# Two conditioned attention layers on one core: the first thirteen steps of every engine put in a new order

## Chip, cores and metric

One core of a Trainium2 chip runs the whole program in one launch. The metric is device time in microseconds (us), the median of three runs. The profile is of one execution.

## What is computed

The input `x` has 16 sequences of 256 tokens with 256 features. Two layers follow each other. In each, and for each sequence:

```
xn = layernorm(x) * w + b
q, k, v = xn @ Wq + bq, xn @ Wk + bk (+ mask), (xn @ Wv + bv) * mask
q = softmax(q over the features of a head);  k = softmax(k over the tokens)
att = k^T v per head;  y = q att            # layer 0: 8 heads, layer 1: 16
scale, shift = split(silu(cond) @ W_emb + b_emb)     # per sequence: "film"
h = layernorm(y) * w2 + b2, then * (1 + scale) + shift
x = x + silu(h) @ W_out + b_out
```

## The kernel before, in words

The work is cut into 32 items: item j is sequence j of layer 0 for j below 16, and sequence j-16 of layer 1 above. An item is 128 partitions by two token tiles by 256 features; there are two buffers of everything (even and odd items). Matrix products run as three fp16 products of a high and a low half (`w_hi`, `w_lo`, `zt_hi`, `zt_lo`), summed in PSUM.

Each engine has its own instruction stream, written out by hand: `first_steps()`, a loop over `step(s)`, and `last_steps()`. Engines wait for each other by semaphores alone, and each works strictly in its own order, so an instruction that waits holds up all that stands behind it. SyncE (SP) issues the loads of the start, the DMA transposes of z and g, the mask rows and the film rows; ScalarE's queue (ACTq) issues the loads of x and of the later weights.

The way of an item through the engines, with lines of the kernel before:

- VectorE (DVE): statistics of x (`x_statistics` L1028, `x_aggregate` L1039); GpSimd (POOL): variance with epsilon `x_ve` (L741) and `x_rstd` by a power (L750); DVE: `x_shift` (L1049); ScalarE (ACT): z (L483) and `z_hi` (L495); DVE: `z_lo` (L1058); SP: transposes to `zt_hi`, `zt_lo` (L293, L301).
- TensorE (PE): `project_k` (L1523, 12 matmuls of 128x256), `project_qv` in two halves of 6 (L1543), transposes of exp(k) and exp(q) (L1561, L1619), `attend` (L1638), `attention_out` (L1666), and `project_out` (L1574).
- DVE: `k_shift` (L1070), `q_maximum`, `q_shift` (L1105, L1115), `att_scale`, `y_divide` (L1169), statistics of y, `y_variance` (L1201), `y_offset` (L1210), `gate`, `g_low`, `residual` (L1250).
- POOL: `y_power` (L759), `normalise_y` (`y_z`, L784), `film_scale` (`h_half`, L217), `film_shift` (`h`, L222), `add_out_bias` (adds the output bias to x, L815) and `k_scaled_heads` (`k_mask`, L772).

At the start the weights of a layer are made: PE forms rows from the raw weights and the layernorm's offset (`k_weight_rows` L1438 and L1440, `qv_weight_rows` L1454); DVE adds the bias row of q and v to the second (`qv_bias_row`, L964), scales the weights and adds the rows (L944); ACT rounds to `w_hi` (L449, L456); DVE makes `w_lo` by a subtraction (L957 for k, L977 for q and v). Only then can `project_k(0)` and `project_qv(0)` run. The film values of layer 0 come from `film_products` (L1475), `film_part_sums` (L1492), `film_columns` on DVE, `turn_film` on PE, a copy on ACT and a store on SP; each item then loads its row back (`film_ab`, L271).

In the repeating part a step takes one item through every stage, each stage some items behind the one before it.

## Time and profile before

| what | value |
|---|---|
| median of 3 runs | 293.02 us (292.11 to 293.97) |
| span of the profiled execution | 290.9 us |
| median less the span | 2.1 us |
| mean granted TensorE clock | 0.987 |
| busy: PE, DVE, POOL, ACT | 259.5, 261.8, 222.5, 217.9 us |
| DMA | 43.59 MB, mean 150 GB/s |

The span runs from the first to the last instruction; the profile does not give the device time of the profiled execution by itself, so what lies around the span is taken as the 2.1 us by which the median exceeds it. All times inside the trace count from the span's start. "k1" below is short for `project_k` of item 1 on PE, and so on.

### The profile page before, as it was taken

Reading aid. Unit: us, or ns where it says so; the run is one execution under the profiler, and the core shown is the slowest. Engines: PE = TensorE matmul, PEld = TensorE weight load, DVE = VectorE, ACT = ScalarE, POOL = GpSimd, SP = SyncE. Lnnn points to the kernel's source line nnn. Section 1 sums busy time; section 2 is a strip of 40 time slices with the busy share of each in tenths; the row PEclk is TensorE's granted clock in tenths of the full one; section 3 lists DMA queues with packets and bytes.
Section 4 is the critical chain, followed back from the end, with each engine's and each line's share of the span. In section 5 each row is a group of like instructions: output and inputs, shape, how many; then the busy total and the mean of one; then the engine's idle time right before and its main releaser. Section 6 shows DMA issues by size and latency. Waiting matters only on the chain.

```text
span 290.9 us, 8968 instructions
## 1 busy us (share of the span) xinstructions
PE 259.5 (89%) x2746; PEld 186.0 (64%) x2746; DVE 261.8 (90%) x868; ACT 217.9 (75%) x497; POOL 222.5 (76%) x298
## 2 busy tenths in 40 slices
PE   0629979997999999999999999999999999999545
PEld 0315656664767676876667777777777777776433
DVE  4695768799999999999999999999999999889981
ACT  2654975786898778886799998999999999687230
POOL 2162956798999999999999989999999888574310
PEclk9998999999999999999999999999999999999997
DMA  6696695769698586666446876685955599795667
GB/s 209 178 230 127 173 261 103 168 144 220 149 214 156 126 114 114 116 112 128 108 110 125 130 122 114 122 135 130 121 125 125 136 165 166 141 195 139 159 147 235
DMA packets 91342, 43.59 MB, mean 150 GB/s; under 512 B 72032, under 2 KB 85408, under 8 KB 91296
## 3 DMA queue, kind: packets, MB, share of 16 engines
q1 hardware_dynamic: 84320, 34.90, 62.7%
q10 hardware_dynamic: 6976, 8.13, 9.5%
q8 instruction: 22, 0.36, 0.6%
q14 instruction: 24, 0.20, 0.3%
HBM read 21.94 MB, written 4.29 MB: 90 GB/s over the span
## 4 chain that ended last, share of the span: by engine, by line
PE 53%; POOL 21%; issue 13%; DVE 5%; DMA 4%; SPq 1%; ACT 1%; POOLq 0%; DVEq 0%; ACTq 0%
PE ps_qv L1543 20%; PE ps_k L1523 9%; PE ps_eo L1574 8%; PE ps_y L1666 6%; POOL x_all L815 4%; POOL y_z L784 4%; PE ps_eq L1619 3%; PE ps_eo L1561 3%; PE ps_eq L1638 3%; POOL y_rstd L759 3%; POOL x_rstd L750 2%; POOL x_ve L741 2%; POOL h_half L217 2%; POOL k_mask L772 1%; POOL h L222 1%
## 5 line engine op out<-in xcount | busy, mean ns | idle before, releaser
L1543 PE MATMUL ps_qv<-w_hi,zt_hi 128*128 128x512 f16 x128 | 49.0, 383 | 0.2 <-DVE q_sub L1115 0.2
L1543 PE MATMUL ps_qv<-w_lo,zt_hi 128*128 128x512 f16 x128 | 48.8, 381 | 0.0
L1543 PE MATMUL ps_qv<-w_hi,zt_lo 128*128 128x512 f16 x128 | 48.6, 379 | 0.0
L784 POOL TENSOR_SCALAR y_z<-y_n,y_rstd,y_shift 128x256 f32<-128x256 f32 x64 | 34.8, 553 | 14.5 <-DVE y_shift L1210 14.3
L815 POOL TENSOR_TENSOR x_all<-x_all,row_b 128x512 f32<-128x512 f32 x32 | 41.0, 1285 | 0.4 <-ACT z L483 0.4
L217 POOL TENSOR_TENSOR h_half<-y_z,film_ab 128x512 f32<-128x512 f32 x30 | 38.3, 1278 | 2.5 <-DMA film_ab<-film_rows 2.3
L483 ACT ACTIVATE z<-x_all,x_shift,x_rstd 128x256 f32<-128x256 f32 x64 | 34.8, 596 | 6.7 <-DVE x_shift L1049 6.5
L1523 PE MATMUL ps_k<-zt_hi,w_hi 128*128 128x256 f16 x128 | 34.9, 273 | 4.4 <-DVE w_lo L957 2.8
L1574 PE MATMUL ps_eo<-wo_hi,gt_hi 128*128 128x256 f16 x120 | 33.2, 277 | 5.5 <-DVE x_all L1250 3.6
L557 ACT ACTIVATE eq_t<-ps_eq 128x512 f32<-128x512 f32 x32 | 19.1, 597 | 23.2 <-PE ps_eq L1619 23.2
L222 POOL TENSOR_TENSOR h<-h_half,film_ab 128x512 f32<-128x512 f32 x28 | 35.7, 1275 | 0.1
L1666 PE MATMUL ps_y<-att_e,eq_t 128*128 128x132 f32 (+1 forms) x256 | 34.8, 279 | 0.8 <-ACT eq_t L557 0.7
L1523 PE MATMUL ps_k<-zt_hi,w_lo 128*128 128x256 f16 x128 | 34.9, 273 | 0.0
L1523 PE MATMUL ps_k<-zt_lo,w_hi 128*128 128x256 f16 x128 | 34.9, 273 | 0.0
L741 POOL TENSOR_SCALAR x_ve<-x_mv 128x2 f32<-128x2 f32 x32 | 16.6, 518 | 23.6 <-DVE x_mv L1039 21.3
L538 ACT ACTIVATE v<-ps_qv,v_mask 128x256 f32<-128x256 f32 x64 | 29.5, 464 | 6.5 <-PE ps_qv L1543 4.9
L506 ACT ACTIVATE ek<-k_neg,k_neg_max 128x256 f32<-128x256 f32 x64 | 31.8, 498 | 2.4 <-DVE k_neg_max L1070 2.1
L1574 PE MATMUL ps_eo<-wo_hi,gt_lo 128*128 128x256 f16 x120 | 33.3, 277 | 0.0
L1574 PE MATMUL ps_eo<-wo_lo,gt_hi 128*128 128x256 f16 x120 | 33.2, 276 | 0.0
L1666 PEld LDWEIGHTS ps_y<-att_e,eq_t 128*128 128x128 f32 x256 | 31.6, 190 | 1.8 <-ACT eq_t L557 0.9
L759 POOL TENSOR_TENSOR y_rstd<-y_ve,neg_half 128x2 f32<-128x2 f32 x32 | 22.7, 709 | 10.4 <-DVE y_ve L1201 10.4
L1070 DVE CUSTOM_DVE_ANT_0 k_neg<-ps_k,m_row 128x256 f32<-128x256 f32 x64 | 24.3, 417 | 1.8 <-PE ps_k L1523 1.6
(105 smaller groups left out, 696.4 us busy)
## 6 DMA issues: line engine op xcount, KB each, us to landing
film_ab<-film_rows SPq DMA_DIRECT2D x32, 256.0 KB, 3.5
m_row<-mask_rows SPq DMA_DIRECT2D x32, 128.0 KB, 4.0
out<-x_all SPq DMA_DIRECT2D x16, 256.0 KB, 3.3
x_all<-in_x ACTq DMA_DIRECT2D x7, 512.0 KB, 4.0
wemb<-in_w_emb ACTq DMA_DIRECT2D x2, 1024.0 KB, 6.9
w_raw<-in_w_in ACTq DMA_DIRECT2D x1, 768.0 KB, 4.6
x_all<-in_x ACTq DMA_DIRECT2D x2, 256.0 KB, 3.8
w_raw<-in_w_in SPq DMA_DIRECT2D x1, 512.0 KB, 5.6
```

The source lines that it names most:

```text
L217: return engine.tensor_tensor(by_token(h_half[p][:, :]), by_token(y_z[p][:, :]), film_ab[p][:, 0:D].unsqueeze(1).to_broadcast([P, T, D]), ...
L222: return engine.tensor_tensor(by_token(h[p][:, :]), by_token(h_half[p][:, :]), film_ab[p][:, D:2 * D].unsqueeze(1).to_broadcast([P, T, D]) ...
L483: last = nc.scalar.activation(part(z[p], t), part(sequence_of(a), t), ACT.Identity, scale=x_rstd[p][:, t:t + 1], bias=x_shift[p][:, t:t + 1])
L506: last = nc.scalar.activation(part(ek[p], c), part(k_neg[p], c), ACT.Exp, scale=-1.0, bias=k_neg_max[p][:, c:c + 1], accum_out=k_sum[p][:, ...
L538: nc.scalar.activation(part(v[p], t), ps_qv[:, t * BANK + D:(t + 1) * BANK], ACT.Copy, scale=v_mask[a.layer][:, m:m + 1]).then_inc(v_ready ...
L759: pool.tensor_tensor(y_rstd[p][:, :], y_ve[p][:, :], neg_half[:, :], ALU.pow).then_inc(y_rstd_ready, 1)
L784: last = pool.tensor_scalar(part(y_z[p], t), part(y_n[p], t), y_rstd[p][:, t:t + 1], y_shift[p][:, t:t + 1], ALU.mult, ALU.add)
L815: pool.tensor_tensor(by_token(sequence_of(a)), by_token(sequence_of(a)), row_b[a.layer][:, bo:bo + D].unsqueeze(1).to_broadcast([P, T, D]) ...
L1523: last = mm(part(ps_k, d).rearrange("p (t s) -> p t s", t=T), w[l][:, c * W + d * P:c * W + (d + 1) * P], zz[p][:, :].rearrange("p (t c s) ...
L1543: last = mm(part(ps_qv, t, BANK), zz[p][:, (t * C + c) * P:(t * C + c + 1) * P], w[l][:, c * W + D:(c + 1) * W], start=(n == 0), stop=(n = ...
L1574: last = mm(part(out_bank(a), t), gg[p][:, (t * C + c) * P:(t * C + c + 1) * P], part(w[l], c), start=(n == 0), stop=(n == 3 * C - 1))
L1666: last = mm(ps_y[:, t * BANK + c * E:t * BANK + (c + 1) * E], eq_t[p][:, c * S + t * P:c * S + (t + 1) * P], part(att_e[l][p], c, E), star ...
```

## The change

Six things are changed.

1. `first_steps()` of every engine is written in another order, and covers thirteen steps where it covered ten; the loops over `step(s)` begin three steps later on every engine and are otherwise the same (but for `y_offset`, which is gone).
2. On PE the `film_products` of layer 0 come after `project_qv(0)` and not before it.
3. The bias row of q and v of layer 0 is added on PE, by a matmul of one row of ones with the bias row, into the PSUM row itself; DVE's `qv_bias_row(0)` goes, and the scaling reads PSUM.
4. The variances of x of items 0 to 3 are made on DVE and not on POOL.
5. `y_offset` (minus mean times rstd, on DVE after POOL's `y_rstd`) is gone. DVE writes a negated mean before the variance, and POOL's `y_z` adds it and multiplies by rstd.
6. The subtractions that make `w_lo` on DVE are `scalar_tensor_tensor` (times 1.0, then subtract) and not `tensor_tensor`. Loads: the k weights go first on SP's queue, the bias row is loaded once (2 KB) and only the output bias is broadcast, and the second sequence goes before the indicators on ACT's queue.

```diff
+            load_columns(0, D, wk_in[0])
             load(col[:, :], columns, col_in)
             load(m0r[:, :], mask0_row, mask_in)
             load(m1r[:, :], mask1_row, mask_in)
-            load_columns(0, D, wk_in[0])
             load_columns(D, 2 * D, wqv_in[0])
-            load(row_b[0][:, :], rows[0].partition_broadcast(P), rows_in[0])
+            load(bias_row[:, :], rows[0:1, 0:2 * D], bias_in)
+            load(row_b[0][:, bo:bo + D], rows[0, bo:bo + D].partition_broadcast(P), rows_in[0])
...
             load(ident[:, :], identity, const_in)
+            load_group(1)
             load(head_ind[:, :], indicators, const_in)
-            load_group(1)
...
+        def varied(j):
+            return (x_ve_early, j + 1) if j < X_VAR_ON_DVE else (x_ve_ready, j - X_VAR_ON_DVE + 1)
...
-                pool.wait_ge(y_shift_ready, j + 1)
+                pool.wait_ge(y_rstd_ready, j + 1)
...
-                    last = pool.tensor_scalar(part(y_z[p], t), part(y_n[p], t), y_rstd[p][:, t:t + 1],
-                                              y_shift[p][:, t:t + 1], ALU.mult, ALU.add)
+                    last = pool.tensor_scalar(part(y_z[p], t), part(y_n[p], t), y_neg[p][:, t:t + 1],
+                                              y_rstd[p][:, t:t + 1], ALU.add, ALU.mult)
...
-                    last = vec.tensor_tensor(w_lo[l][:, w], w_raw[l][:, w], w_hi[l][:, w], ALU.subtract)
+                    last = vec.scalar_tensor_tensor(w_lo[l][:, w], w_raw[l][:, w], 1.0, w_hi[l][:, w], ALU.mult, ALU.subtract)
...
             def qv_weights(l):
-                dve.wait_ge(qv_row_made, l + 1)
-                full_weights(l, D, 2 * D, qv_row[l][:, :], wqv_full)
+                if l == 0:
+                    dve.wait_ge(qv_rows_done, 1)
+                    dve.wait_ge(fold_ready, 1)
+                    full_weights(l, D, 2 * D, qv_weight_row, wqv_full)
+                else:
+                    dve.wait_ge(qv_row_made, 1)
+                    full_weights(l, D, 2 * D, qv_row[:, :], wqv_full)
...
             def y_variance(a):
...
-                    dve.wait_ge(y_rstd_ready, j - 1)
...
                     dve.wait_ge(y_z_ready, j - 1)
-                vec.scalar_tensor_tensor(y_shift[p][:, :], y_mv[p][:, 0:3 * T:3], -1.0, y_rstd[p][:, :], ALU.mult, ALU.mult)                   .then_inc(y_shift_ready, 1)
+                vec.tensor_scalar(y_neg[p][:, :], y_mv[p][:, 0:3 * T:3], -1.0, None, ALU.mult)
...
                     last = mm(qv_weight_row, part(fold[l], c, P), w_raw[l][:, c * W + D:(c + 1) * W],
-                              start=(c == 0), stop=(c == C - 1))
+                              start=(c == 0), stop=(l == 1 and c == C - 1))
+                if l == 0:
+                    pe.wait_ge(consts_made, 1)
+                    pe.wait_ge(bias_in, 16)
+                    last = mm(qv_weight_row, bias_ones[:, :], bias_row[:, :], start=False, stop=True)
                 last.then_inc(qv_rows_done, 1)
...
                 project_k(at(0))
-                unused_products()
-                film_products(0)
                 project_qv(at(0), 0)
                 project_qv(at(0), 1)
+                film_products(0)
+                turn_exp_k(at(0), at(-1))
                 film_part_sums(0)
...
             first_steps()
-            for s in range(10, 34):
+            for s in range(13, 34):
                 step(s)
```

Three places of the new order follow, as the built programs have it.

VectorE, while the weights of q and v are made. Before, from the sum of the bias row to the low halves (`k_neg` is `k_shift(0)`, the digit behind a name is the buffer):

```order
L964 SCALAR_TENSOR_TENSOR qv_row0<-row_b0,ps_y 128x512
L1039 BN_AGGR x_mv0<-x_stats0 128x2 x2
L1028 BN_STATS x_stats1<-x_all 128x6 x2
L944 SCALAR_TENSOR_TENSOR w_raw0<-w_raw0,lnw0,qv_row0 128x512 x2
L1058 SCALAR_TENSOR_TENSOR z_lo1<-z1,z_hi1 128x512
L1049 SCALAR_TENSOR_TENSOR x_shift0<-x_mv0,x_rstd0 128x2
L1039 BN_AGGR x_mv1<-x_stats1 128x2 x2
L1070 ISA k_neg0,k_neg_max0<-ps_k,m_row0 128x256
L1070 ISA k_neg_max0 128x1
L1070 ISA k_neg0,k_neg_max0<-ps_k,m_row0 128x256
L1070 ISA k_neg_max0 128x1
L977 TENSOR_TENSOR w_lo0<-w_raw0,w_hi0 128x512 x2
```

The same engine now, from the low half of the k weights on:

```order
L1039 SCALAR_TENSOR_TENSOR w_lo0<-w_raw0,w_hi0 128x256 x2
L1006 TENSOR_SCALAR v_mask0<-m0c 128x32
L1007 TENSOR_SCALAR v_mask1<-m1c 128x32
L1115 BN_STATS x_stats0<-x_all 128x6 x2
L1026 SCALAR_TENSOR_TENSOR w_raw0<-w_raw0,lnw0,ps_y 128x512 x2
L1126 BN_AGGR x_mv0<-x_stats0 128x2 x2
L1064 SCALAR_TENSOR_TENSOR w_lo0<-w_raw0,w_hi0 128x512 x2
L222 TENSOR_SCALAR x_ve0<-x_mv0 128x2
L1115 BN_STATS x_stats1<-x_all 128x6 x2
L1126 BN_AGGR x_mv1<-x_stats1 128x2 x2
L1146 SCALAR_TENSOR_TENSOR x_shift0<-x_mv0,x_rstd0 128x2
L1077 SCALAR_TENSOR_TENSOR cond_s<-cond_tanh_half,cond 128x4x16
```

The low halves of q and v stand one short row behind their scaling now, ahead of `z_lo` of item 1 and of `k_shift(0)`; the sum of the bias row is gone.

GpSimd in the same stretch. Before, from the third variance on (`x_all<-x_all,row_b0` is `add_out_bias`):

```order
L741 TENSOR_SCALAR x_ve0<-x_mv0 128x2
L750 TENSOR_TENSOR x_rstd0<-x_ve0,neg_half 128x2
L741 TENSOR_SCALAR x_ve1<-x_mv1 128x2
L815 TENSOR_TENSOR x_all<-x_all,row_b0 128x512 x2
L750 TENSOR_TENSOR x_rstd1<-x_ve1,neg_half 128x2
L815 TENSOR_TENSOR x_all<-x_all,row_b0 128x512
```

And now, from the second power on:

```order
L811 TENSOR_TENSOR x_rstd1<-x_ve1,neg_half 128x2
L811 TENSOR_TENSOR x_rstd0<-x_ve0,neg_half 128x2
L811 TENSOR_TENSOR x_rstd1<-x_ve1,neg_half 128x2
L222 TENSOR_SCALAR x_ve0<-x_mv0 128x2
L811 TENSOR_TENSOR x_rstd0<-x_ve0,neg_half 128x2
L876 TENSOR_TENSOR x_all<-x_all,row_b0 128x512
L833 TENSOR_SCALAR k_mask0<-head_ind,k_rsum0 128x4 x2
```

The first `add_out_bias` now stands behind the power of item 4, where two of them stood ahead of the power of item 3.

TensorE around the film products. Before, from the end of `project_k(0)`:

```order
L1523 MATMUL ps_k<-zt_hi0,w_hi0 128x256
L1523 MATMUL ps_k<-zt_lo0,w_hi0 128x256
L1523 MATMUL ps_k<-zt_hi0,w_lo0 128x256
L1475 MATMUL ps_y<-wemb0,cond_s 32x512 x4
L1543 MATMUL ps_qv<-w_hi0,zt_hi0 128x512
L1543 MATMUL ps_qv<-w_lo0,zt_hi0 128x512
L1543 MATMUL ps_qv<-w_hi0,zt_lo0 128x512
```

And now, from the end of `project_qv(0)` to the first product of k1:

```order
L1676 MATMUL ps_qv<-w_hi0,zt_hi0 128x512
L1676 MATMUL ps_qv<-w_lo0,zt_hi0 128x512
L1676 MATMUL ps_qv<-w_hi0,zt_lo0 128x512
L1608 MATMUL ps_y<-wemb0,cond_s 32x512 x4
L1694 MATMUL ps_eo<-ident,ek0 128x128 x4
L1625 MATMUL ps_y<-part_sum,film_parts 128x16 x4
L1771 MATMUL ps_eq<-v0,ek_row0 32x32 x16
L1656 MATMUL ps_k<-zt_hi1,w_hi0 128x256
```

The film products stand behind the twelve products of `project_qv(0)`, and `attend(0)` (`ps_eq<-v0,ek_row0`) now comes before k1.

## Rows read from the trace of the kernel before

**Rows 1.** The chain that ended last: start, duration (us), what.

```profile
14.40 1.47 PE ps_k L1523 x12
15.87 5.13 issue
20.99 1.94 PE ps_y L1475 x8
22.93 3.13 PE ps_qv L1543 x12
26.06 0.80 PE ps_y L1492 x8
27.34 1.31 PE ps_k L1523 x12
...
30.05 0.39 PE ps_eq L1638 x32
...
49.15 4.01 DMA film_ab<-film_rows
...
160.64 1.31 PE ps_k L1523 x12
...
168.15 1.31 PE ps_k L1523 x12
```

**Rows 2.** Stretches: length, busy PE, PEld, DVE, ACT, POOL, PE clock, DMA share, GB/s.

```profile
27.18:72.56 45.38, 41.33 (x448) 28.40 (x445) 38.47 (x136) 33.67 (x78) 33.64 (x51) 1.00 0.81 175
72.56:145.39 72.83, 70.90 (x777) 51.06 (x775) 69.94 (x231) 58.32 (x133) 68.91 (x95) 1.00 0.71 134
145.39:258.49 113.10, 112.96 (x1262) 83.65 (x1261) 111.03 (x383) 101.49 (x236) 99.83 (x117) 1.00 0.72 134
```

**Rows 3.** The same view for one step of layer 0, from k9 to k10.

```profile
87.83:95.59 7.76, 7.69 (x86) 5.47 (x85) 7.36 (x27) 6.24 (x14) 7.27 (x11) 1.00 0.79 142
```

**Rows 4.** Timeline of POOL, two rows in layer 0, two in layer 1: start, us, what.

```profile
63.83 0.69 POOL L759 TENSOR_TENSOR y_rstd<-y_ve,neg_half 128x2 f32<-128x2 f32 x1
64.83 1.09 POOL L784 TENSOR_SCALAR y_z<-y_n,y_rstd,y_shift 128x256 f32<-128x256 f32 x2 [0.30 <-DVE y_shift L1210]
...
181.45 0.73 POOL L741 TENSOR_SCALAR x_ve<-x_mv 128x2 f32<-128x2 f32 x1
182.27 0.70 POOL L750 TENSOR_TENSOR x_rstd<-x_ve,neg_half 128x2 f32<-128x2 f32 x1
```

**Rows 5.** Timeline of the start, all engines: start, us, what.

```profile
6.57 2.08 PE L1438 MATMUL ps_y<-w_raw,fold 128*128 128x256 f32 x4 [6.57 <-DMA w_raw<-in_w_in]
9.29 2.30 PE L1454 MATMUL ps_y<-w_raw,fold 128*128 128x512 f32 x4
15.56 1.40 DVE L944 SCALAR_TENSOR_TENSOR w_raw<-w_raw,lnw,qv_row 128x512 f32<-128x512 f32 x2
16.33 1.29 ACT L456 ACTIVATE w_hi<-w_raw 128x512 f16<-128x512 f32 x2 [2.50 <-DVE w_raw L944]
```

**Rows 6.** Timeline of DVE and POOL from 18 us on.

```profile
18.15 2.93 POOL L815 TENSOR_TENSOR x_all<-x_all,row_b 128x512 f32<-128x512 f32 x2
18.37 3.27 DVE L977 TENSOR_TENSOR w_lo<-w_raw,w_hi 128x512 f16<-128x512 f32 x2
```

**Rows 7.** DMA issues: what, KB, us from issue to landing; four short windows of the start.

```profile
wemb<-in_w_emb ACTq DMA_DIRECT2D x1, 1024.0 KB, 7.8
cond<-in_cond_t ACTq DMA_DIRECT2D x1, 32.0 KB, 5.6
zt_lo<-z_lo SPq DMA_TRANSPOSE x1, 2.9
zt_hi<-z_hi SPq DMA_TRANSPOSE x1, 6.6
```

**Rows 8.** One line's view, `z_lo` on DVE: duration ns min/median/max.

```profile
L1058 DVE SCALAR_TENSOR_TENSOR z_lo<-z,z_hi x32: 652/659/693, 9.9 to 248.1; 128x512 f16<-128x512 f32 x32
```

**Rows 9.** The stretches' view again, two microseconds of the start.

```profile
22.00:24.00 2.00, 2.00 (x12) 0.47 (x5) 0.00 (x0) 0.60 (x1) 1.43 (x2) 0.55 1.18 194
```

More of the change, by code:

```diff
@@ L385, in _ @@
             first_steps()
-            for s in range(13, 43):
+            for s in range(16, 43):
                 step(s)
@@ L696, in _ @@
             first_steps()
-            for s in range(9, 34):
+            for s in range(12, 34):
                 step(s)
@@ L888, in _ @@
             first_steps()
-            for s in range(7, 32):
+            for s in range(10, 32):
                 step(s)
@@ L900, in constants @@
                 vec.memset(z_plus[:, :], Z_SCALE)
+                vec.memset(bias_ones[:, :], W_SCALE / D)
                 for p in range(2):
@@ new lines, in first_steps @@
+                q_shift(at(3))
+                y_variance(at(1))
+                x_offset(at(6))
+                x_statistics(at(8))
+                k_shift(at(4))
+                y_sums(at(2))
+                x_aggregate(at(8))
+                y_divide(at(2))
+                att_scale(at(3))
+                x_statistics(at(9))
+                z_low(at(5))
+                y_statistics(at(2))
+                x_offset(at(7))
+                y_aggregate(at(2))
+                q_maximum(at(4))
@@ new lines, in first_steps @@
+                y_variance(at(2))
+                z_low(at(6))
+                q_shift(at(4))
+                x_offset(at(8))
+                x_aggregate(at(9))
+                k_sums(at(4))
+                gate(at(0))
+                k_weights(1)
+                qv_bias_row(1)
+                k_shift(at(5))
+                g_low(at(0))
+                y_sums(at(3))
+                z_low(at(7))
+                gate(at(1))
+                y_divide(at(3))
+                att_scale(at(4))
@@ L1323, in step @@
+                k_sums(at(5))
+                y_statistics(at(3))
+                q_maximum(at(5))
+                y_aggregate(at(3))
+                q_shift(at(5))
+                y_variance(at(3))
+                k_shift(at(6))
+                y_sums(at(4))
+                g_low(at(1))
+                y_divide(at(4))
+                z_low(at(8))
+                k_sums(at(6))
+                y_statistics(at(4))
+                qv_weights(1)
+                y_aggregate(at(4))
             def step(s):
@@ L1398, in _ @@
             first_steps()
-            for s in range(7, 35):
+            for s in range(10, 35):
                 step(s)
@@ L1719, in first_steps @@
                 attention_out(at(4))
-                attend(at(5), at(4))
+                turn_exp_k(at(5), at(-1))
                 project_qv(at(6), 0)
                 project_qv(at(6), 1)
+                attend(at(5), at(4))
                 project_out(at(0), at(5))
                 turn_exp_q(at(5), at(5))
+                project_k(at(7))
+                attention_out(at(5))
+                turn_exp_k(at(6), at(0))
+                project_qv(at(7), 0)
+                attend(at(6), at(5))
+                project_qv(at(7), 1)
+                project_out(at(1), at(6))
+                turn_exp_q(at(6), at(6))
+                project_k(at(8))
+                attention_out(at(6))
+                turn_exp_k(at(7), at(1))
+                project_qv(at(8), 0)
+                project_qv(at(8), 1)
+                attend(at(7), at(6))
+                project_out(at(2), at(7))
+                turn_exp_q(at(7), at(7))
+                project_k(at(9))
+                attention_out(at(7))
+                turn_exp_k(at(8), at(2))
+                project_qv(at(9), 0)
+                attend(at(8), at(7))
+                project_qv(at(9), 1)
+                project_out(at(3), at(8))
+                turn_exp_q(at(8), at(8))
             def step(s):
```

328 lines of the change are left out of this document (202 added, 126 removed).

## The prediction

> **What bounds the kernel now.** I read the chain of waits first. It has three parts. Up to about 27 us it runs through the making of the weights and the start of PE: `project_k(0)` ends at 15.87, PE then stands for 5.13 us until the film products at 20.99, `project_qv(0)` follows at 22.93 and k1 only at 27.34 [rows 1]. From there to the end of layer 0 it lies mostly on POOL, after a wait for a film row that was issued at 49.15 and took 4.01 us to land [rows 1]. In layer 1 it is PE: k18 and k19 stand at 160.64 and 168.15, a step of 7.51 us [rows 1].
>
> Second, busy time by stretch. From k1 to k7 PE is busy 41.33 of 45.38 us, so 4.05 us are idle; from k7 to k16 it is 70.90 of 72.83; from k16 to k31 it is 112.96 of 113.10 [rows 2]. So nothing can be won in layer 1 unless PE's work shrinks, which it doesn't. In layer 0 a step is 7.76 us with DVE busy for 7.36 [rows 3], while PE by itself needs the 7.51 of layer 1.
>
> Third, the timeline of POOL in such a step: `y_rstd` starts at 63.83 for 0.69, but `y_z` only at 64.83, since `y_shift` is made on DVE in between [rows 4]. POOL has no other wait there: its steps are what sets 7.76.
>
> **The change, part by part.** The sum is made against the span of 290.9 us; the median of the runs is 2.1 above it, and I add that at the end.
>
> *The start, up to k1.* What PE waits for in the 5.13 us is not one thing. The film products wait for the film weights, which land 7.8 us after their issue [rows 7], and `project_qv(0)` behind them needs the low halves of its weights, which DVE ends at 18.37 + 3.27 = 21.64 [rows 6]. Taking the film products away from there alone would thus give at most about 1.3 us (22.93 - 21.64); it is the making of the weights that must come earlier.
>
> Worked forward in the new order: the rows for k and for q and v take PE from 6.57 to 11.59 [rows 5]. Their start could come earlier, since the k weights go first on the queue, or later, since PE also waits for the indicators, which now stand behind the second sequence; the condition vector, which stood behind that sequence before, took 5.6 us to land [rows 7], and from an issue near 2.2 that would be 7.8. I leave the start at 6.6. The bias matmul is added behind: two of q and v's matmuls were recorded as four passes and took 2.30 [rows 5], so one costs about 1.15, and the row is ready at 12.75. In exchange DVE's sum of the bias row goes. Scaling takes 1.40 on DVE and the high halves 1.29 for two on ACT [rows 5], one behind the other by halves: 14.15, then 14.8. The low halves stand next on DVE and cost 0.66 each, as `z_lo` does, an instruction of the same form and size [rows 8]: 15.5. So `project_qv(0)` starts near 15.6, 7.3 us earlier than 22.93.
>
> Not all of that reaches k1. `project_qv(0)` takes up to 3.13 us [rows 1], to 18.7. The film weights are issued by ACT behind the k weights' high halves: the k rows end where those of q and v begin, at 9.3, and scaling and rounding 256 columns take about half of the 1.40 and 1.29 of 512 [rows 5], so near 11 with a short tanh; they land 7.8 later, at 18.9, just behind. Film products 1.94, a copy on ACT of 0.65 (one of the two in rows 5), the sums 0.80 [rows 1], then `attend(0)` at 0.39 [rows 1]: k1 starts near 22.8, against 27.34: **4.5 us**. The other inputs of k1 fit: `z_lo` of item 1 ends at about 17.8 in DVE's new order (15.5 and some 2.3 of short instructions and itself), its transpose is 2.9 us from issue to landing [rows 7].
>
> Bounds: k1 at 21.3 if the clock stays up (in 22 to 24 us it was granted at 0.55, so at its lower level of 1.2 GHz, after PE had stood 5.13 us [rows 9, 1]; in the new order PE stands only about 1.7 us before `project_qv(0)`) and the film weights come 0.5 earlier; at 25 if the indicators come 1.2 later and a transpose of z(1) takes 6.6, as one did [rows 7].
>
> The Trainium skill (SBUF — State Buffer, section "SBUF: two separate sides") says that VectorE and GpSimd share a port pair under an exclusive lock, which an instruction of VectorE with two inputs in SBUF takes for its whole length. The trace agrees for the low halves: two of them took 3.27 where two `z_lo` take 1.3, side by side with two `add_out_bias` that took 2.93 [rows 6, 8]. By that rule the new instruction, which also has two inputs in SBUF, would be held up as well, so the other form by itself would be worth nothing.
>
> I count on the moves alone for those 2 us: in the new order only a short `x_rstd` stands beside the low halves, and the first `add_out_bias` comes behind the power of item 4. If the form were what counts, the sum would be the same.
>
> *From k1 to k7.* Work on PE is unchanged here; what can go are its 4.05 idle us. The film row that held POOL at 49.15 to 53.16 [rows 1] is now asked for behind a film chain that ends earlier by the same 4 us, and first y, h and g stand earlier on POOL and ACT than they did. But each engine has a long list of new neighbours, SP's queue among them: transposes there wait for PE to free a buffer, and film rows wait behind them. I take half: **2.0 us**, bounds 0 and 4.05.
>
> *The step of layer 0.* POOL's `y_z` now needs only POOL's own `y_rstd`. Such a pair on POOL shows in layer 1: `x_ve` 0.73 long, and `x_rstd` 0.82 after its start [rows 4], so 0.09 between. `y_z` then starts 0.69 + 0.09 = 0.78 behind `y_rstd`, not 1.00: 0.22 a step, and 7.76 becomes 7.54, just above PE's 7.51. Over the nine steps from k7 to k16: **2.0 us**. Bounds 0 (if POOL then waits for DVE's `y_ve` by as much) and 9 times 0.25, PE's own limit. In layer 1 PE is the bound, and the same 0.22 is worth nothing.
>
> *What I cost at nothing.* The negated mean takes the place of `y_shift` on DVE, one short instruction for another. Four variances go to DVE, which is idle around them, and leave POOL. The memset of ones and the load of 2 KB lie beside the first loads; the broadcast of the bias falls by 256 KB. The waits on `bias_in` and `wqv_full` hold `project_k(0)` and the film products, both of which wait for later things anyway. The columns of the second layer's fold go from the first 4 us of DVE to a place behind `q_shift(0)`, 0.7 us; if that is not covered, k2 pays it, within the half that I left.
>
> Sum: 4.5 + 2.0 + 2.0 = 8.5. Span 290.9 - 8.5 = 282.4; with 2.1 around it 284.5 us.
>
> **The rivals.**
>
> *The start is won, and half of it is lost again.* For it: `project_qv(0)` gains 7.3 but k1 only 4.5, because one load of 7.8 us decides; DMA was busy for 0.81 of the stretch from k1 to k7 [rows 2], and the new order asks for the same bytes in less time, so transposes of 2.9 can become 6.6 [rows 7]. Against it: 256 KB less are loaded. k1 at 25 gives 2.3, no idle time goes later, and POOL's step gives 1.5 of its 2.0: 3.8 in all, 289.2 us.
>
> *All of PE's idle time goes.* k1 at 21.3 (6.0), all of 4.05, and layer 0 at PE's pace (2.25): 12.3, so 280.7 us. For it: PE has work at hand in most of these holes. Against it: DVE needs 7.36 of each 7.51 and has no room to catch up a late item.
>
> *The change doesn't do what it says:* the film weights, not the low halves, set `project_qv(0)` through another wait, and POOL's step stays 7.76 because it waits for `y_ve`. Then only a little of k1 is left, some 1 us: 292 us.
>
> *Slower: the lock in the steady part.* In 32 places `z_lo` was never longer than 0.693 [rows 8], so it never had to wait for a long POOL instruction. Without the wait for `y_shift` POOL's instructions stand elsewhere against DVE's. If `z_lo` now falls behind the start of a POOL addition, it waits as the low halves did, by up to (3.27 - 1.3) / 2 = 1.0 us a step. DVE's step of 7.36 then passes 7.76 from a wait of 0.4 on. At 0.7 it is 8.06: 0.3 in nine steps of layer 0 and 0.55 in fifteen of layer 1 are 11.0 us, less 6.5 of the start, so 4.5 slower: 297.5 us. The Trainium skill's rule on that page (whoever starts first holds the pair) would do just this. Against it: POOL has slack in layer 1 (99.83 busy of 113.10 [rows 2]) and follows DVE's variance there, so the order of the two would settle as it is.
>
> **How the numbers follow.** My forecast 0.64 (its own range 281.5 to 287.5); half lost again 0.20; all idle time gone 0.08; doesn't do what it says 0.05; slower by the lock 0.03. The range from 280.5 to 289.5 holds the forecast, the second case nearly whole and the third just; it leaves out the last two. A measurement of this kernel tells about 1% from no change, so faster means below 290.1: the forecast and the third case whole and 0.17 of the second make 0.89. Within 1%: 0.03 of the second and 0.05 of the fourth, 0.08. Slower by over 1%: 0.03.
>
> **What would show it.** In the new profile: `project_qv(0)` near 15.6 and the two low halves at 1.3 us together; the film products near 19; k1 near 22.8; POOL's `y_z` 0.78 behind `y_rstd`, with no wait on DVE in layer 0; a step of 7.5 from k7 to k16; k16 near 137; PE busy without a gap in layer 1, and a tail as long as before. The forecast is wrong if k1 comes after 25, if idle time of PE between k1 and k16 grows beyond its 6 us, or if `z_lo` is longer than 0.7 in the steady part.

## The result: 297.75 us, slower than before

| | before | after |
|---|---|---|
| median | 293.49 us (4 executions) | 297.75 us (4: 295.88 to 300.76) |
| ratio after / before | | 1.011, 95% interval 1.006 to 1.016 |
| span of the profiled execution | 290.9 us | 299.0 us (the longest of the four) |

The forecast was 284.5, with a range from 280.5 to 289.5; the kernel came out 1% slower instead. The ratios here leave out executions that are over 1.5% longer than the fastest of the same kernel; the medians do not.

Where the profiled execution lost its time, by the starts of the key projections on PE (f1 is a repaired version, below):

| stretch, us | before [rows 2] | predicted | after | f1 |
|---|---|---|---|---|
| start to k1 | 27.2 | 22.8 | 28.0 | 22.8 |
| k1 to k7 | 45.4 | 43.4 | 46.7 | 45.2 |
| k7 to k16 | 72.8 | 70.8 | 78.2 | 72.0 |
| k16 to k31 | 113.1 | 113.1 | 113.4 | 113.3 |
| k31 to the end | 32.4 | 32.4 | 32.7 | 32.6 |

So in this execution the start won nothing, and layer 0 lost 6.7 us, 6.2 of them between k8 and k9. It is the longest of the four, though (the others span 294.1, 294.5 and 297.4 us), so its holes are on the large side. In the traces of e3 and e5 to e8 below, whose start is the same or all but the same, k1 stands at 26.1 to 27.5; in those of e2 and f2, which have the same load at the second place, the hole there is 4.6 and 2.9 us. The chain of waits of the profiled execution after the change shows both places (columns as in [rows 1]):

```profile
11.24 6.96 DMA zt_lo<-z_lo
...
18.29 2.72 PE ps_k L1656 x12
21.00 3.92 PE ps_qv L1676 x12
24.93 1.04 PE ps_y L1608 x8
...
84.68 7.96 DMA gt_lo<-g_lo
...
92.77 2.72 PE ps_eo L1707 x12
```

The first key projection, k0, started at 18.29 where it started at 14.40 [rows 1]: the low half of its input's transpose took 7 us to come home, and that same transfer had taken 2.9 [rows 7]. At 84.68 the same happens to a gate transpose, and `project_out(2)` waits 4.8 us for it. And the twelve products behind each wait take 2.72 us; k0's twelve took 1.47 before [rows 1]. The view by stretches (columns as in [rows 2]) shows why:

```profile
14.00:16.00 2.00, 0.00 (x0) 0.00 (x0) 2.00 (x7) 1.61 (x3) 0.05 (x1) 1.00 0.88 232
16.00:18.00 2.00, 0.00 (x0) 0.00 (x0) 1.62 (x8) 1.24 (x3) 1.50 (x2) 0.69 1.12 314
18.00:20.00 2.00, 1.71 (x9) 1.22 (x10) 0.16 (x1) 0.72 (x1) 0.21 (x1) 0.50 1.10 351
...
90.00:92.00 2.00, 0.00 (x0) 0.00 (x0) 0.13 (x1) 0.00 (x0) 1.81 (x5) 0.96 1.31 149
92.00:94.00 2.00, 1.23 (x6) 0.87 (x7) 0.16 (x1) 0.00 (x0) 1.89 (x4) 0.50 1.12 306
```

The number before the last two is the granted clock. It is at its lower level (0.50, so 1.2 GHz) when PE has stood for 5.7 and 4.8 us, and PE comes back at half speed. Each of these two holes costs itself and, on the twelve products behind it alone, another 1.25 us. Not every hole does: behind one of 1.76 us in f1 and one of 2.15 us in e10 the granted clock stayed at 1.00.

What lies beside the late transposes? The timeline of the two DMA queues, SP's and ACT's (start, us to issue, what):

```profile
11.24 1.25 SPq L312 DMA_TRANSPOSE zt_lo<-z_lo  x1
...
11.40 0.39 ACTq L424 DMA_DIRECT2D wemb<-in_w_emb  x1
...
51.76 0.38 ACTq L424 DMA_DIRECT2D x_all<-in_x  x1
51.91 3.97 SPq L312 DMA_TRANSPOSE zt_lo<-z_lo  x2
...
84.49 0.37 ACTq L424 DMA_DIRECT2D wemb<-in_w_emb  x1
84.68 1.20 SPq L332 DMA_TRANSPOSE gt_lo<-g_lo  x1
```

and the DMA view of the two windows (us from issue to landing at the end):

```profile
wemb<-in_w_emb ACTq DMA_DIRECT2D x1, 1024.0 KB, 6.5
...
zt_lo<-z_lo SPq DMA_TRANSPOSE x1, 7.0
...
wemb<-in_w_emb ACTq DMA_DIRECT2D x1, 1024.0 KB, 7.8
...
gt_lo<-g_lo SPq DMA_TRANSPOSE x1, 8.0
```

At these three places ACT had issued a load of 512 KB or 1 MB within 0.2 us of a transpose that PE needed next. The middle pair belongs to a hole of 2.15 us ahead of k5; the landing of its transpose is not in this trace, but in e5 and e7, which have the same order there, it comes home 0.5 and 0.6 us behind the load and k5 starts 0.1 later. In the other two pairs, too, the transpose came home just behind its load: 11.40 + 6.5 = 17.9 for the film weights, 11.24 + 7.0 = 18.2 for the transpose; 92.3 and 92.6 at the second. The Trainium skill (DMA: Bandwidth & Descriptors, section "Queues, rings and completion order") says that ScalarE's and SyncE's queues are served by the same sixteen transfer engines, and that a completion counts only after every earlier write of its engine, across the queues. The landings agree with that. Whether the data or only the completion is late can be read from the packets: the transpose moves as 512 packets of under 512 B, the load as packets of 2 KB. The DMA view counts, for the first pair in 12.5 to 14 and 14 to 18 us, and for the second in 85 to 89.4 and 89.4 to 92:

```profile
DMA packets 122, 0.25 MB, mean 167 GB/s; under 512 B 0, under 2 KB 0, under 8 KB 122
DMA packets 1127, 1.09 MB, mean 273 GB/s; under 512 B 576, under 2 KB 740, under 8 KB 1127
...
DMA packets 479, 0.94 MB, mean 215 GB/s; under 512 B 18, under 2 KB 18, under 8 KB 479
DMA packets 741, 0.53 MB, mean 202 GB/s; under 512 B 547, under 2 KB 547, under 8 KB 741
```

In both pairs the data itself is late: the transpose's small packets move only when much of the load has gone. At the second place a load of a film row (256 KB), issued on SyncE's queue at 83.47 ahead of the transpose, moves first and lands at 89.5. There the transpose stands behind two things, and e3 and e7 below take away one each.

The rows that the forecast named, after:

```profile
28.02:74.72 46.70, 42.41 (x424) 28.61 (x415) 42.42 (x138) 33.20 (x78) 36.12 (x52) 0.96 0.79 166
74.72:152.95 78.23, 72.86 (x774) 52.79 (x774) 69.00 (x229) 57.14 (x133) 67.97 (x95) 0.96 0.67 127
152.95:266.34 113.39, 113.28 (x1263) 83.32 (x1260) 112.33 (x382) 102.28 (x236) 96.10 (x119) 1.00 0.77 133
```

PE's idle time from k1 to k16 is 4.29 + 5.37 = 9.66 us, where it was 6.0. All three signs that the prediction named for being wrong are there: this, k1 after 25, and a `z_lo` longer than 0.7 in the steady part (1.6 at 150.4 us, below).

### The profile page after: what moved, and what is told of

It is laid out like the page before. It is cut to its first block, busy times and chain, and to the rows that moved or that the text cites. A ratio compares the mean times of both kernels' runs of the same rounds, so it can differ in the third digit from the quotient of the medians.

```text
span 299.0 us, 8912 instructions
## 1 busy us (share of the span) xinstructions
PE 264.4 (88%) x2748; PEld 188.5 (63%) x2748; DVE 263.6 (88%) x872; ACT 218.4 (73%) x497; POOL 215.5 (72%) x294
## 3 DMA queue, kind: packets, MB, share of 16 engines
HBM read 21.68 MB, written 4.29 MB: 87 GB/s over the span
## 4 chain that ended last, share of the span: by engine, by line
PE 71%; DVE 10%; DMA 7%; issue 6%; ACT 3%; SPq 2%; POOL 0%; DVEq 0%; ACTq 0%; POOLq 0%
PE ps_qv L1676 24%; PE ps_k L1656 14%; PE ps_eo L1707 10%; PE ps_y L1799 8%; PE ps_eq L1752 4%; PE ps_eo L1694 4%; DMA gt_lo<-g_lo 3%; PE ps_eq L1771 3%; DMA zt_lo<-z_lo 2%; DMA x_all<-in_x 1%; DVE y_stats L1277 1%; DVE g_lo L1329 1%; DVE y_n L1266 1%; SPq L322 1%; DVE ps_g L1320 1%
## 5 line engine op out<-in xcount | busy, mean ns | idle before, releaser
L227 POOL TENSOR_TENSOR h_half<-y_z,film_ab 128x512 f32<-128x512 f32 x30 | 39.1, 1302 | 7.4 <-issue 5.5
L1656 PE MATMUL ps_k<-zt_hi,w_hi 128*128 128x256 f16 x128 | 36.5, 286 | 8.5 <-DMA zt_lo<-z_lo 5.7
L1707 PE MATMUL ps_eo<-wo_hi,gt_hi 128*128 128x256 f16 x120 | 33.3, 277 | 11.2 <-DMA gt_lo<-g_lo 5.8
L820 POOL TENSOR_TENSOR y_rstd<-y_ve,neg_half 128x2 f32<-128x2 f32 x32 | 23.3, 727 | 23.6 <-DVE y_ve L1296 23.6
L845 POOL TENSOR_SCALAR y_z<-y_n,y_neg,y_rstd 128x256 f32<-128x256 f32 x64 | 35.0, 556 | 3.1
L1656 PE MATMUL ps_k<-zt_lo,w_hi 128*128 128x256 f16 x128 | 36.6, 286 | 0.0
L1656 PE MATMUL ps_k<-zt_hi,w_lo 128*128 128x256 f16 x128 | 36.6, 286 | 0.0
L811 POOL TENSOR_TENSOR x_rstd<-x_ve,neg_half 128x2 f32<-128x2 f32 x32 | 23.2, 727 | 14.6 <-DVE x_ve L222 13.4
```

What stands on the lines that cost most here:

```text
L227: return engine.tensor_tensor(by_token(h_half[p][:, :]), by_token(y_z[p][:, :]), film_ab[p][:, 0:D].unsqueeze(1).to_broadcast([P, T, D]), ...
L845: last = pool.tensor_scalar(part(y_z[p], t), part(y_n[p], t), y_neg[p][:, t:t + 1], y_rstd[p][:, t:t + 1], ALU.add, ALU.mult)
L1656: last = mm(part(ps_k, d).rearrange("p (t s) -> p t s", t=T), w[l][:, c * W + d * P:c * W + (d + 1) * P], zz[p][:, :].rearrange("p (t c s) ...
L1707: last = mm(part(out_bank(a), t), gg[p][:, (t * C + c) * P:(t * C + c + 1) * P], part(w[l], c), start=(n == 0), stop=(n == 3 * C - 1))
```

## The experiments

Theory A: the new order puts large loads beside transposes that PE waits for. Theory B: the transposes are late for another reason of the new order, whatever the loads do. Theories C (the place in SyncE's own queue) and D (a stretched short instruction in the second layer's steps) came up on the way. The kernel before was timed beside each batch, at 293.6 to 294.1 us.

**e1: the kernel before, with the load moved to where the change has it.**

```diff
                 k_weights_high(0)
+                later_loads(1)
                 x_normalise(at(1))
                 z_high(at(1))
-                later_loads(1)
```

> The kernel before, with one line moved: the 1 MB load of the first film weights is issued right after the high half of the key weights (near 11.4 us, beside the low half of the first input's transpose) instead of after the second input's high half (13.1 us). Theory A, a large load issued beside a transpose makes that transpose land late: the low half takes 6 us or more to land where it took 2.9, and the first key projection starts at 17 us or later where it started at 14.4; k1 hardly moves (within 1 us of 27.3), because before the film products waited for the same load, and the time stays within 292 to 295. Theory B, the transposes are late for another reason of the new order (the queue they stand in, or VectorE and GpSimd shutting each other out): the low half still lands in about 3 us and the first key projection starts by 15.

Measured: 295.98 us, ratio 1.003 (0.998 to 1.008). k0 at 16.78 and not 14.40, k1 at 25.66; in the DMA view

```profile
wemb<-in_w_emb ACTq DMA_DIRECT2D x1, 1024.0 KB, 5.5
...
zt_lo<-z_lo SPq DMA_TRANSPOSE x1, 5.6
```

One moved line does it in the old order too, a little weaker than expected: the load left 0.67 us behind the transpose, which took 5.6 us for 6; k0 fell just short of 17, and k1 lies farther from 27.3. B's landing of 3 us is excluded. Two parts of the expectation failed: k1 came 1.5 us sooner, because the film products got their weights sooner (they start at 19.43, before at 20.99 [rows 1]), and the median lies 1 us above the 292 to 295 expected, with new holes of 2.8 us near 30 us and of 1.9 ahead of k9. The ratio shows no difference from the kernel before.

**e2: the kernel after, with that load put back.**

```diff
                 cond_half_tanh()
-                later_loads(1)
                 x_normalise(at(1))
                 qv_weights_high(0)
-                later_loads(2)
                 z_high(at(1))
+                later_loads(1)
                 x_normalise(at(2))
                 z_high(at(2))
+                later_loads(2)
```

> The kernel after, with the first film weights' load put back behind the second input's high half and the next input group's and output weights' loads behind the third's, as in the kernel before. Theory A: the low half of the first transpose lands in 3 to 4 us, the first key projection starts near 14.5 where it started at 18.3, k1 between 24 and 26 where it was 28.0; the time falls by 2 to 4 us, to about 294. Theory B: the first key projection stays at 17 to 18.5 and the time stays at 297 to 298.

Measured: k0 at 13.73 and k1 at 24.43, as A has it, but 301.65 us. The group of inputs that I moved along landed late for VectorE's statistics, and the transposes that stood behind those met the next load. Timeline:

```profile
27.55 1.19 SPq L304 DMA_TRANSPOSE zt_hi<-z_hi  x1
27.63 0.39 ACTq L424 DMA_DIRECT2D w_raw<-in_w_in  x1
```

and chain:

```profile
27.55 6.47 DMA zt_hi<-z_hi
...
34.06 2.74 PE ps_k L1656 x12
```

k2 sat 3 us for that transpose and again ran at half speed. The expectation of the time failed: a hole was closed at one place and opened at another, and the one ahead of `project_out(2)`, whose load was not moved, stayed at 4.6 us.

**e3: the kernel after, with the two later loads moved and the start left.**

```diff
-                later_loads(7)
                 z_high(at(6))
...
                 g_high(at(0))
+                later_loads(7)
                 z_high(at(7))
                 half_tanh(at(1))
+                later_loads(10)
                 exp_k(at(5))
...
-                later_loads(s - 2)
+                if s != 12:
+                    later_loads(s - 2)
```

> The kernel after, with two later loads moved to where the transfers stand idle: the second film weights (1 MB) from step 12 (84.5 us) to behind the second half tanh (near 61 us), the input group of 512 KB from 51.8 us to behind the first high gate (near 57 us); the start is left as it is. Theory A: the hole of 4.8 us ahead of the third output projection (near 88 us) and the one of 2.15 us ahead of k5 (55.6 us) both go, and with them the stretches at half the clock behind them: k16 near 146 where it was 153, the time 291 to 293. Theory B: both holes stay within 1 us of their size and the time stays at 297 to 298.

Measured: 292.01 us (10 executions), ratio to before 0.991 (0.987 to 0.995), k16 at 144.8. The chain at the former 4.8 us hole:

```profile
82.95 3.49 DMA gt_lo<-g_lo
...
86.57 1.47 PE ps_eo L1709 x12
```

The transpose is home in 3.49, the hole is 0.45, the products run at full speed. The hole ahead of k5 is gone. A holds at both places; B is out. Not all of the distance from the profiled execution is the edit's: k1, which comes before both loads, stood at 26.39 here and at 28.02 there.

**e4: the kernel before, with the negated mean alone** (`y_offset` goes, `y_neg` is written ahead of `y_ve`, POOL's `y_z` waits for `y_rstd`, as in the change).

> The kernel before in its old order, with one part of the change alone: y's offset as a negated mean written ahead of the variance, so that GpSimd's normalising no longer waits for VectorE's offset. By the prediction's third term y_z follows y_rstd on GpSimd without a wait and the steady step of the first layer shortens by 0.2 us: k10 to k16 in 48.5 where it took 49.8, the time 290 to 292. Rival, the wait is only moved (GpSimd's y_rstd waits longer for the variance, which now stands behind the negated mean): k10 to k16 stays at 49.8 and the time within 292 to 294.5.

Measured: 293.23 us, ratio 0.997 (0.993 to 1.000). k10 to k16 took 48.48, as predicted, and k7 to k16 took 70.92 where [rows 2] has 72.83 (72.67 up to k16's first product): the third term is real in layer 0, nearly in full. The medians differ by 0.9 us alone. In the trace k1 stood 1.05 us later than in the kernel before, which this edit does not explain, and the second layer's step went from 7.51 to 7.57 in most steps; k16 to k31 took 113.39 for 113.10, so 0.3 us of loss there.

**e5: half the load at the bad place, the other half a step later.**

```diff
+                if s == 11:
+                    load_chunked(wemb[1][:, EC * D:2 * EC * D], w_emb[1][EC * P // 2:EC * P], EC // 2, wemb_in[1])
```

(and the first half alone at `s == 10`.)

> The kernel after, with the second film weights loaded in two halves of 512 KB, one at step 12 where the whole stood (near 84.5 us) and one a step later. Theory A (the transpose shares the transfer engines with the bytes that the load puts in front of it): the hole ahead of the third output projection shrinks with the bytes, from 4.8 us to 1.5 to 3 us, and the low gate's transpose lands in 5 to 6.5 us where it took 8.0. Theory C (the transpose only waits for its place in SyncE's queue, whatever ScalarE loads): the hole stays within 0.5 us of 4.8.

Measured: the hole is 2.21 us, the transpose takes 5.0, and again it lands as its load does (82.97 + 5.1 = 88.1; 83.51 + 5.0 = 88.5); 294.4 us of two executions.

```profile
wemb<-in_w_emb ACTq DMA_DIRECT2D x1, 512.0 KB, 5.1
...
gt_lo<-g_lo SPq DMA_TRANSPOSE x1, 5.0
```

Half the bytes go with a smaller hole, in the range that A gave. That it is the dose is not shown: the whole load left a hole of 4.8 us in the kernel after and one of 2.9 in f2.

**e7: the kernel after, with one film row behind the gate's low half in SyncE's queue.**

```diff
-                film_rows_of(at(5))
                 turn_g_low(at(2))
+                film_rows_of(at(5))
```

> The kernel after, with the film rows of the sixth item put behind the third item's low gate in SyncE's queue (they were issued 1.2 us ahead of it); ScalarE's loads stay as they are. Theory C (SyncE's own queue delays the transpose): the hole of 4.8 us ahead of the third output projection falls below 2 us. Theory A (ScalarE's 1 MB load beside it): the hole stays above 3.5 us; the time stays at 296 to 300.

Measured: the hole is 1.36 us, so C was right here and A's figure wrong; 294.77 us, ratio 1.003 (1.000 to 1.007), below A's 296 to 300. The timeline of both queues, and the DMA view's count of packets from 82.4 to 83.6 us:

```profile
80.35 2.31 SPq L332 DMA_TRANSPOSE gt_lo<-g_lo  x1
82.11 0.38 ACTq L424 DMA_DIRECT2D wemb<-in_w_emb  x1
...
DMA packets 545, 0.20 MB, mean 164 GB/s; under 512 B 513, under 2 KB 513, under 8 KB 545
```

The transpose's issue lasts from 80.35 to 82.66, so it leaves beside the load again, but with no film row ahead of it in its own queue. All its data moves in 1.2 us, ahead of the load's; its landing is counted only at 86.8, 0.8 us ahead of the load's. In the kernel after, its input had been ready since 77.1 us, and its data moved only after the film row's (above). So the hole of 4.8 us needs both, the film row ahead in SyncE's queue (C) and the load beside (A): without the load it is 0.45 (e3), without the film row 1.36. What is left with the load is a late completion: the data had moved 3 us before it counted, as the rule on completions above has it.

**e6 and e8: attempts on the start and on a hole at 67 us.** e6 is e3 with `later_loads(1)` behind `x_normalise(at(1))`; e8 is e6 with `later_loads(8)` and `(9)` at the end of the first steps.

> The kernel of e3 (the two later loads moved) with the first film weights' load also moved, from ahead of the second input's normalising (11.4 us) to right behind it (12.4 to 13 us); the next group's and output weights' loads stay where they are. Theory A: the low half of the first transpose lands within 4 us, the first key projection starts between 14 and 15.3 where it took 17.45, the film products wait for their weights until 19 to 20.5, k1 between 23.5 and 25.5 where it was 26.4; the time falls 1 to 3 us below e3, to 289 to 291. Theory B: the first key projection stays at 17 or later and the time within 1 us of e3.

> The kernel of e6 with the last input group (512 KB) and the second output weights (256 KB) also moved, from the place where they were issued beside two gate transposes (near 67 to 71 us) to the end of the first steps (near 85 us). Theory A: the holes of 1.7 and 1.0 us near 67 to 69 us in e3 shrink to under 1 us together, unless the loads now meet the transposes there; the time 0 to 2 us below e6, near 288. Theory B: no change from e6.

Measured: e6 290.66 us (0.989, 0.981 to 0.996), e8 291.73 (0.992, 0.988 to 0.996). In e6 the load was issued at 11.59 all the same, ahead of the start (11.81) of the normalising that it now stands behind in ACT's order; in e9, behind work that waits for VectorE, it was held until 15.2. So a place in ACT's order does not hold a DMA issue back here, and a wait does. So e6 is e3's program in effect, k0 stayed at 17.60, and the experiment says nothing of A; the 1.3 us between the two medians is what two sets of executions of one thing differ by. In e8 the holes at 67 to 69 us stayed at 0.96 and 1.00, though the loads were gone from there: A's expectation failed; f1 looks at another cause.

**e9 and e10: the start again, behind a wait that holds.** Both on e3. e9 issues the next input group and then the film weights behind `qv_weights_high(0)`, and the output weights one load later; e10 adds the split:

```diff
                 if s == 0:
                     load_group(2)
+                    load_chunked(wemb[0][:, 0:EC * D], w_emb[0][0:EC * P // 2], EC // 2, wemb_in[0])
                 if s == 1:
-                    load_chunked(wemb[0], w_emb[0], EC, wemb_in[0])
+                    load_chunked(wemb[0][:, EC * D:2 * EC * D], w_emb[0][EC * P // 2:EC * P], EC // 2, wemb_in[0])
```

> The kernel of e3 with the first film weights' load behind the high half of the query and value weights and behind the next input group (near 14.8 us, after the first transpose is home), the first output weights one load later. Theory A: the low half of the first transpose lands in 3 to 3.6 us, the first key projection starts at 13.5 to 14.8 where it took 17.45; the film products now wait for their weights until 21 to 23, so that k1 stands only at 24 to 25.5 where it was 26.4; the time 0.5 to 2.5 us below e3. Theory B: the first key projection stays at 17 or later.

> The kernel of e9 with the first film weights in two halves: 512 KB right behind the third input group at 4.7 us, where the transfers run before the first transpose is ready, and 512 KB near 14.8 us. Theory A: the first transpose's halves land within 1 us of e9, the first key projection at 13.5 to 15, the film weights are home 1.5 to 3 us sooner than in e9, k1 at 22.5 to 24 (the prediction had 22.8), the time 1 to 2.5 us below e9, near 288. Rival: the early half delays the key and query and value weights on the shared transfer engines; the first key projection at 15.5 or later and nothing won on e9.

Measured: e9 290.97 us (0.986, 0.978 to 0.993): k0 at 13.69, but the film products stood for their weights until 21.87 and k1 came at 26.24, later than expected. e10 287.68 us (0.979, 0.973 to 0.985): k0 at 14.68, film products at 20.62, k1 at 23.79. In the kernel after, the DMA view shows the transfers idle from 9.4 to 11.2 us; the early half, home at 13.68, fills this time, at the price of k0, which comes 1 us later than in e9.

**f2: the start of e10 alone, on the kernel after.**

> The kernel after, with the start of e10 alone (first film weights in two halves at 4.7 and near 14.8 us, the first output weights a load later); the later loads stay where the change put them. If the losses are those of three separate holes and add up, this wins back the start's share: the first key projection at 13.5 to 15, k1 at 23 to 25 where it was 28.0, the holes ahead of k5 and of the third output projection as in the kernel after, the time 3 to 5 us below it, 292.5 to 295. Rival: the start's gain is eaten by the later holes, which then grow by as much; the time within 1.5 us of 297.8.

Measured: 293.73 us, with k0 at 14.05 and k1 at 23.48. The holes that were left in did not stay as in the kernel after: 1.88 us ahead of k5 and 2.85 ahead of `project_out(2)`. By the medians the start is worth 4.0 us, the later loads (e3) 5.7, both together (e10) 10.1, which agrees with a plain sum. But f2's six executions go from 286.85 to 299.3, so its 4.0 is uncertain by more than the difference; the firmer number is k1 in the traces, 28.02 or 26.1 to 27.5 without this edit and 23.48 with it. e10's four, with the later holes closed, go from 286.20 to 289.24.

**f1: e10, with the first gate's low half ahead of the eighth input's high half in SyncE's queue.**

```diff
+                turn_g_low(at(0))
                 turn_z_high(at(7))
                 mask_row(at(7))
-                turn_g_low(at(0))
```

> The kernel of e10 with the first gate's low half put ahead of the eighth input's high half in SyncE's queue. In e10 its data stood ready at 55.4 us, it was issued at 60.0 behind a transpose that waited for its own input, and landed 6.3 us later; the first output projection sat 2.1 us for it. Theory C (the place in SyncE's own queue): issued near 56, home before 64.3, the hole under 0.6 us, the time 0.5 to 2.5 us below e10. Theory A alone: beside the 1 MB load near 55.5 us it lands as late as before and the hole stays at 1.5 us or more.

Measured: 288.46 us (0.982, 0.979 to 0.986), not below e10 as expected. The hole fell from 2.14 to 0.55, as C had it. The transpose was issued at 54.82, though, beside the load that I had moved there myself, and was home only at 64.12, 0.3 behind it:

```profile
wemb<-in_w_emb ACTq DMA_DIRECT2D x1, 1024.0 KB, 9.3
...
gt_lo<-g_lo SPq DMA_TRANSPOSE x1, 9.3
```

The same transfer, late by as much as ever, costs next to nothing where PE asks for it 9.5 us after its issue. But the gain didn't last: k7, for one, now sat 1.76 us, for a reason that the profile does not name.

**e11 and f3: the second layer's step.** e11 is e10, f3 is f1 (there in the second layer alone), with

```diff
+                do(x_offset, item(s, 1))
                 do(q_maximum, item(s, 4))
-                do(x_offset, item(s, 1))
```

> The kernel of e10 with VectorE's x_shift put ahead of q_max in every steady step, so that it no longer runs as GpSimd's y_z starts. Theory D (in the second layer x_shift takes 0.32 us where it took 0.16, because y_z now starts ahead of it, and this sets the step of 7.57 us where it was 7.51): x_shift back at 0.16, the second layer's step back at 7.51, the time 0.5 to 1 us below e10. Rival: the next VectorE instruction takes the same stretch in its place; the step stays at 7.57 and the time at e10's.

> The kernel of f1 with x_shift put ahead of q_max in the second layer's steps alone. Theory D: the second layer's step at 7.51 us where e10 had 7.55, the time 0.4 to 1 us below f1. Rival: no difference from f1 beyond what one execution differs from the next.

In the kernel after, one step of layer 1 on POOL and DVE, and the group of `x_shift` there (us in all, mean ns); then the same group in e11:

```profile
229.02 1.10 POOL L845 TENSOR_SCALAR y_z<-y_n,y_neg,y_rstd 128x256 f32<-128x256 f32 x2
...
229.26 0.32 DVE L1146 SCALAR_TENSOR_TENSOR x_shift<-x_mv,x_rstd 128x2 f32<-128x2 f32 x1
...
L1146 DVE SCALAR_TENSOR_TENSOR x_shift<-x_mv,x_rstd 128x2 f32<-128x2 f32 x9 | 2.9, 324 | 0.0
```

```profile
L1149 DVE SCALAR_TENSOR_TENSOR x_shift<-x_mv,x_rstd 128x2 f32<-128x2 f32 x9 | 1.4, 152 | 0.0
```

`x_shift` ends at 229.58, when the first half of `y_z` (229.02 + 0.55) ends: it stood for it. Moved ahead, it takes 152 ns, and the step is 7.51 in e11 and f3 against 7.56 in e10 and f1. D is right in the trace, at 0.3 us in all from k16 to k31 (113.33 in f1, 112.99 in f3). In the time it isn't seen, nor could it be: f3 288.20 us (0.980, 0.977 to 0.984) against f1's 288.46, whose executions go from 287.69 to 290.06. e11's ten go from 287.55 to 293.33, median 292.38 (ratio 0.986, 0.980 to 0.992, from four of them). Its early part, the same program as e10's up to 85 us, had k8 at 80.37 where e10 had it at 76.80; that is how far two executions differ, not the edit.

e10, f1 and f3 are the fastest versions, 1.8 to 2.1% below the kernel before, and their times lie in the predicted range, though not by the predicted sum (below).

## Why the prediction was wrong

*The start (4.5 us): the step that failed is the overlap.* The working moved the film weights' load to "near 11" and let it lie beside k0's transpose at no cost. It followed the weights and put `project_qv(0)` near 15.6; it never followed k0's own input. It took 2.9 us for a transpose from a row where that load was issued 2.1 us behind it. The other row, the 6.6 that it kept for a bound, was a transpose issued beside a load of 512 KB. The timeline of the kernel before, us to issue:

```profile
18.80 0.38 ACTq L395 DMA_DIRECT2D x_all<-in_x  x1
18.85 1.25 SPq L293 DMA_TRANSPOSE zt_hi<-z_hi  x1
```

So a price for the overlap was at hand, and the text didn't ask what a transpose becomes beside a load. In the trace the transpose took 7.0, k0 started at 18.29 and `project_qv(0)` at 21.00, and k1 came at 28.02 for 22.8.

What the working says of the weights is right: the two low halves take 1.31 us together (1.3 predicted), and once the load is out of the way (f1), k0 starts at 13.82, `project_qv(0)` at 15.90 (15.6 predicted), the film products at 19.62 (18.9) and k1 at 22.79 (22.8). But f1 loads half of the film weights at 4.7 us, which the change does not do; with the load as a whole put later, k1 came at 24.43 (e2) and 26.24 (e9). And the hit on k1 is in part luck: the film products came 0.7 late, and took 1.11 us at full clock where 1.94, a row at the lower clock, was counted. In f1 the clock is granted in full from 14 to 24 us:

```profile
14.00:24.00 10.00, 8.28 (x87) 4.98 (x86) 8.14 (x29) 8.21 (x17) 3.78 (x5) 1.00 0.76 175
```

*The idle time from k1 to k7 (2.0 us): wrong.* "I take half" named no wait that would go. After the change the hole ahead of k5 was new, and even in f1 the stretch is 45.16 us against 45.38: 0.2. Here f1's stretches beside [rows 2]:

```profile
22.79:67.95 45.16, 41.07 (x422) 27.91 (x414) 42.90 (x138) 33.67 (x78) 36.07 (x50) 1.00 0.86 192
67.95:139.91 71.96, 70.46 (x773) 51.11 (x774) 68.60 (x228) 56.46 (x131) 69.16 (x98) 1.00 0.70 129
139.91:253.24 113.33, 113.23 (x1263) 83.31 (x1260) 112.26 (x382) 102.22 (x236) 95.84 (x119) 1.00 0.69 133
```

*The step of layer 0 (2.0 us): right per step; the count of steps was not.* `y_z` follows `y_rstd` by 0.80 (0.78 predicted), and a plain step is 7.48 in f1 (7.54 predicted). But of the nine steps from k7 to k16 only two took 7.77 and 7.76 before; three already took 7.48 to 7.50, and four, which carry the second layer's weights and other work, 8.4 to 9.2. In e4, which has this part alone, the nine gave 1.9 us, near the 2.0 but from other steps: the two won 0.3 each, and three of the four won 0.2 to 0.6. In f1 the nine gave 0.9, since the first took 8.56. In the kernel after itself, the hole of 4.8 us and the slow clock behind it made the same stretch 5.4 us longer; no term of the sum stood for that.

*What was costed at nothing.* The short instructions were right but for `x_shift`: its delay of 0.17 us makes the step 0.06 us longer from 184 us on. What the list lacked is the DMAs of ACT's new order, put at nothing without a word: the later loads all move against SP's transposes, and only the date of the film weights was followed. At 51.8 us this cost 2.15 us of PE, and at 84.5 another 4.8.

*The rivals.* The lock (0.03) had the right sign, and even the time (297.5), by another cause: that is luck. It is there: beside `x_shift`, `z_lo` was up to 1.77 us long where the trace of before never had more than 0.693 [rows 8]:

```profile
L1155 DVE SCALAR_TENSOR_TENSOR z_lo<-z,z_hi x32: 629/660/1772, 9.9 to 256.7; 128x512 f16<-128x512 f32 x32
```

Four of 32 are over 0.7 (at 69.0, 80.2, 150.4 and 158.6 us), and no wait of PE is put down to them. The rule of the Trainium skill that the prediction cites (SBUF — State Buffer, section "SBUF: two separate sides") agrees with both rows: the longest `z_lo` started at 69.05, 0.05 us behind a POOL addition that ended at 70.27, and ended 0.55 us after it. "Half lost again" named the right thing, "transposes of 2.9 can become 6.6", but priced it as a smaller gain at k1, with no idle time back, and not as holes with a slow clock behind them, which no case had. A transpose of 6.6 for 2.9 us [rows 7] ahead of a product that waits is a hole of 3.7, and the slow clock [rows 9] adds to it; two of those on a start that is not won would have been the case on the slower side.

What stays open: why executions of the same program differ by up to 12 us when the later holes are left in (f2), why some holes bring the lower clock and others don't, and what opens the hole of 1.76 us ahead of k7 in f1.

## What to carry to other kernels

When a change moves instructions, list every DMA that it moves, on every queue, and write beside each load which transfers the critical engine will be waiting for until the load has landed (here up to 9.3 us later), and what stands ahead of them in their own queue; a duration from issue to landing holds only for the company it was measured in. A large load belongs where the transfers are idle or where nothing small is due, in pieces if need be, and behind a wait if it must not run ahead. And price a hole in PE with the slow clock that may come behind it.

## What the runs showed that was not expected

In the sixteen traces, 33 transposes of 128 KB were issued between 0.2 us ahead of a load of 512 KB or more on the other queue and 0.6 us behind it. The landing of 32 is on record: every one came home behind its load, by 0.2 to 2.0 us, and 4.2 to 9.3 us after its issue; elsewhere one took as little as 2.4. What is late differs. In the kernel after the transpose's packets themselves move late; in e7 they have all moved by 83.6, and only the landing counts 3 us later. In e1, where it was issued 0.67 us ahead, it came home 0.5 us before the load, but still took 5.6.

Two programs with the same instructions up to 85 us (e10, e11) differed by 3.6 us at k8. And a DVE instruction of two elements was held to the end of a POOL instruction that had started 0.24 us before it, in every step from 184 us on.
